# A two-layer decoder on one core: two norms moved to VectorE, TensorE waits left out, dummy matmuls added, all engines reordered

## The edit

Four things are changed at once. `x0_norm` and `x1_norm` leave ScalarE: VectorE computes `(y_ - mean) * rstd` in one operation, and GpSimd makes no `shift` for these two. A table, `COVERED`, names for each TensorE stage the waits, and the range of tiles, that earlier waits already hold in the new order; those waits are not issued. Fourteen steps `warm0` to `warm13` of four bfloat16 matmuls with 512 columns each go into PSUM banks that nothing reads: three lie among the first tile's steps, eleven among the last tile's, the last of them between its `x1_out` and its `x1_turn_h`. The order on every engine and most PSUM banks are new.

```diff
+WARMS = [f"warm{n}" for n in range(14)]
+SETUP_STAGES += WARMS
...
-START = (0, 2211, 4419, 6627, 8835, 11044, 13250, 15463, 17672, 19878, 22086, 24292, 26502, 28713, 30926,
...
+START = (0, 2310, 4622, 6939, 9254, 11568, 13881, 16193, 18513, 20823, 23137, 25450, 27763, 30077, 32387,
+         34700)
...
+    PE=dict(v_bias=0, turn_up0=46719, l0_project=46970, turn_up1=47483, cproj_bias=48628, x0_kv=48970,
+        l0_lat=49033, turn_up2=49231, l0_latent=49337, l0_scores=49406, warm0=49541, l0_mix0=49962,
...
+        x1_up2=56738, x1_down=56807, x1_down2=56831, f1_turn_x=58175, f1_out=58541, warm3=85795, warm10=85984,
+        warm8=86226, warm9=86436, warm4=86928, warm6=87464, warm11=87994, warm13=88007, warm12=89137,
+        warm7=90215, warm5=90664),
...
+        x0_attend=72759, x0_affine=72865, x0_norm=73097, f0_quant=73298, f0_scale=73400, f0_level=73418,
...
+        x1_affine2=79174, x1_norm=79228, f1_quant=79300, f1_scale=79310, f1_level=79410, f1_out=80405),
...
-NEW_X = ["l0_norm", "x0_norm", "f0_norm", "l1_norm", "x1_norm", "f1_norm"]
+NEW_X = ["l0_norm", "f0_norm", "l1_norm", "f1_norm"]
+CENTERED = ["x0_norm", "x1_norm"]
 AFFINES = ["x0_affine", "x1_affine1", "x1_affine2"]
-PLAIN = ["l0_out", "x0_affine", "f0_down", "l1_out", "x1_affine2", "f1_out"]
+PLAIN = ["l0_out", "f0_down", "l1_out", "f1_out"]
...
+COVERED = {
+    ("f0_turn_h2", "dequant"): (0, 16), ("f0_turn_x", "free.xt"): (0, 3),
+    ("f0_turn_x", "l1_spread.iv"): (0, 16), ("f0_up", "free.s0"): (0, 16), ("f0_up", "x1_up.h0"): (0, 16),
+    ("f0_up2", "f0_turn_x.xt"): (0, 16), ("f1_out", "f1_turn_x.xt"): (0, 14), ("f1_out", "free.o"): (14, 16),
...
+    ("x1_up", "x1_turn_h.xt"): (0, 15), ("x1_up2", "free.h1"): (0, 15), ("x1_up2", "l1_back.yb"): (0, 16),
+    ("x1_up2", "x1_turn_h.xt"): (0, 16), ("x1_value", "free.y"): (0, 16), ("x1_value", "x1_mix0.t0"): (0, 16),
+    ("x1_value", "x1_mix0.t1"): (0, 16), ("x1_value", "x1_mix0.t2"): (0, 16),
+    ("x1_value", "x1_values.v"): (0, 16), ("x1_values", "came_ctx"): (0, 16),
+}
...
+        def normed(engine, i, name, b):
+
+            if name in NEW_X:
+                engine.wait_ge(x_new, at("ACT", i, NEW_X, name, b))
+            else:
+                engine.wait_ge(centered, at("DVE", i, CENTERED, name, b))
...
-                "l0_norm": norm("l0_norm", "l0_out"), "x0_norm": norm("x0_norm", "x0_affine"),
+                "l0_norm": norm("l0_norm", "l0_out"),
                 "f0_norm": norm("f0_norm", "f0_down"), "l1_norm": norm("l1_norm", "l1_out"),
-                "x1_norm": norm("x1_norm", "x1_affine2"), "f1_norm": norm("f1_norm", "f1_out"),
+                "f1_norm": norm("f1_norm", "f1_out"),
...
+            def center(stage, of):
+                def f(i, b):
+                    dve.wait_ge(rooted, at("POOL", i, NORMS, of, b))
+                    if stage == "l0_norm":
+                        dve.wait_ge(stored[b], came_by(i, 1, 1))
+                    dve.tensor_scalar(x_[:, b, :], y_[:, b, :], mean_var[:, b, 0:1], rstd[:, b:b + 1],
+                                      ALU.subtract, ALU.mult).then_inc(centered, 1)
...
+                "x0_norm": center("x0_norm", "x0_affine"), "x1_norm": center("x1_norm", "x1_affine2"),
...
+            def covered(stage, i, b, name):
+
+
+                first, last = COVERED.get((stage, name), (0, 0))
+                return i is not None and first <= i * GROUP + b < last
+
+            def need(stage, i, b, name, signal, value):
+                if not covered(stage, i, b, name):
+                    pe.wait_ge(signal, value)
+
+            def need_empties(stage, i, keys):
+                wait_empties(pe, i, [key for key in keys if not covered(stage, i, key[1], key[0] + "." + key[2])])
+
             def free(i, key, moved=()):
 
                 k, n = place(i, key)
-                wait_empties(pe, i, [m for m in moved if place(i, m)[0] != k])
+                need_empties(key[0], i, [m for m in moved if place(i, m)[0] != k])
                 if n > 0:
-                    pe.wait_ge(empty[k], n)
+                    if i is None or not covered(key[0], i, key[1], "free." + key[2]):
+                        pe.wait_ge(empty[k], n)
                     before_ = OCCUPANT[k, n - 1]
                     if before_[0] == "l0_lat" and k < 3:
                         last = WHERE["l0_lat", before_[1], "s3"]
-                        pe.wait_ge(empty[last[0]], last[1] + 1)
+                        if i is None or not covered(key[0], i, key[1], "l0_lat.s3"):
+                            pe.wait_ge(empty[last[0]], last[1] + 1)
                 return bank[k]
...
+            def warm(name):
+                def f(i, b):
+                    dst = free(None, "p_" + name)
+                    for n in range(3):
+                        ins = mm(dst[:, :], ident_bf, bcst[:, P:P + 512])
+                    filled(ins, None, "p_" + name)
+                    emptied(mm(dst[:, :], ident_bf, bcst[:, P:P + 512]), None, "p_" + name)
+                return f
...
-                pe.wait_ge(came_xT[b % 2], came_by(i, b // 2 + 1, 2))
+                need("l0_project", i, b, "came_xT", came_xT[b % 2], came_by(i, b // 2 + 1, 2))
...
-                wait_empty(pe, i, ("l0_project", b, "qk"))
+                need_empties("l0_lat", i, [("l0_project", b, "qk")])
...
-                pe.wait_ge(x_new, at("ACT", i, NEW_X, norm, b))
+                if not covered(stage, i, b, "normed"):
+                    normed(pe, i, norm, b)
```

More of the change, by code:

```diff
@@ L64 @@
 """.split()
+WARMS = [f"warm{n}" for n in range(14)]
+SETUP_STAGES += WARMS
 PIECES = ("up0", "up1", "up2", "down0", "down1", "last")
-START = (0, 2211, 4419, 6627, 8835, 11044, 13250, 15463, 17672, 19878, 22086, 24292, 26502, 28713, 30926,
-         33136)
+START = (0, 2310, 4622, 6939, 9254, 11568, 13881, 16193, 18513, 20823, 23137, 25450, 27763, 30077, 32387,
+         34700)
 SLOTS = dict(
[L71 to L102, removed]
-)
@@ L104 @@
-BANKS = {"p_g": 4, "p_qk0": 6, "p_qk1": 5, "p_v": 6, "l0_project.qk": 6, "l0_v.v": 6, "l0_lat.s0": 0,
[7 rows of a table removed]
+    PE=dict(v_bias=0, turn_up0=46719, l0_project=46970, turn_up1=47483, cproj_bias=48628, x0_kv=48970,
+        l0_lat=49033, turn_up2=49231, l0_latent=49337, l0_scores=49406, warm0=49541, l0_mix0=49962,
+        l0_mix1=49974, l0_mix2=50034, l0_mix3=50047, l0_v=50248, l0_spread=50402, l0_value=50452, l0_out=50506,
+        wo_bias=50595, x0_mix=50765, turn_down1=50922, x0_turn_x=50950, x0_project=50983, turn_last=51064,
+        x0_attend=51228, f0_turn_x=51816, f0_up=51894, f0_up2=51999, warm2=52365, f0_turn_h=52561,
+        f0_turn_h2=52692, f0_down=52717, f0_down2=52719, l1_turn_x=53061, l1_project=53061, l1_scores=53178,
+        l1_mix0=53630, l1_mix2=53645, l1_mix1=53646, l1_mix3=53650, x1_keys=53691, l1_spread=53714,
+        l1_value=53754, l1_ma=53789, l1_back=53930, l1_ma_value=53970, l1_out=54202, x1_turn_x=54455,
+        x1_project=54505, x1_scores=54722, x1_values=55089, x1_mix0=55411, x1_mix1=55419, x1_mix2=55456,
+        x1_mix3=55482, x1_spread=55582, x1_value=55595, warm1=55638, x1_out=55675, x1_turn_h=56012, x1_up=56276,
+        x1_up2=56738, x1_down=56807, x1_down2=56831, f1_turn_x=58175, f1_out=58541, warm3=85795, warm10=85984,
+        warm8=86226, warm9=86436, warm4=86928, warm6=87464, warm11=87994, warm13=88007, warm12=89137,
+        warm7=90215, warm5=90664),
@@ new lines @@
+    DVE=dict(quant_up0=0, columns=51, round_up0=1994, v_bias=4636, quant_up1=10992, round_up1=65248,
+        quant_up2=67188, round_up2=69169, x0_kv=70544, l0_rope=70758, cproj_bias=71147, quant_down0=71260,
+        l0_peaks=71293, l0_scores=71395, round_down0=71550, quant_down1=71873, l0_inv=71896, round_down1=72105,
+        l0_back=72348, l0_out=72348, quant_last=72426, x0_mix=72467, round_last=72572, wo_bias=72732,
+        x0_attend=72759, x0_affine=72865, x0_norm=73097, f0_quant=73298, f0_scale=73400, f0_level=73418,
+        x1_mask=73664, f0_gate=73770, f0_gate2=73864, h_quant=73869, h_scale=73946, h_level=74038,
+        f0_down=74558, l1_project=74805, l1_scores=74839, l1_peaks=75026, l1_inv=75337, l1_back=75428,
+        x1_keys=75429, l1_below=75579, l1_ma=75613, l1_e=75693, l1_ma_back=75780, l1_out=76065, x1_peaks=76782,
+        x1_scores=76840, x1_inv=77005, x1_back=77268, x1_out=77357, x1_affine1=77413, x1_down=78747,
+        x1_affine2=79174, x1_norm=79228, f1_quant=79300, f1_scale=79310, f1_level=79410, f1_out=80405),
@@ new lines @@
+    ACT=dict(turn_up0=0, l0_project=127, turn_up1=170, turn_up2=1756, l0_latent=2481, l0_exp3=2576,
+        l0_exp0=2634, l0_exp1=2742, l0_exp2=2743, l0_copy1=2799, l0_copy0=2826, l0_v=2975, l0_spread=3049,
+        l0_norm=3624, turn_down1=3680, x0_turn_x=4082, x0_project=4325, turn_last=4558, f0_turn_x=4862,
+        f0_up=4890, f0_turn_h=5200, f0_turn_h2=5330, f0_norm=5589, l1_turn_x=5611, l1_project=5948, l1_ka=6234,
```

(70 more changed lines are left out.)

## The program it belongs to

```python
# L0_attn: latent causal attention with rope, 16 heads
# L0_xattn: linear cross attention on ctx, then its own layer norm with gamma and beta
# L0_ffn: gated FFN, FP4 block quantisation of inputs and weights (256 -> 704 -> 256)
# L1_attn: causal attention plus a second, "moving average" attention on its errors
# L1_xattn: softmax cross attention, layer norm, ReLU FFN (256 -> 1024 -> 256), layer norm
# L1_ffn: linear layer on FP6 block-quantised inputs and weights
def _layernorm(x, axis=-1, eps=1e-05):
    m = jnp.mean(x, axis=axis, keepdims=True)
    v = jnp.var(x, axis=axis, keepdims=True)
    return (x - m) / jnp.sqrt(v + eps)

x = _layernorm(x + _L0_attn_ref(x, ...), axis=-1)
x = _layernorm(x + _L0_xattn_ref(ctx_1024, x, ...), axis=-1)
x = _layernorm(x + _L0_ffn_ref(x, ...), axis=-1)
x = _layernorm(x + _L1_attn_ref(x, ...), axis=-1)
x = _layernorm(x + _L1_xattn_ref(x, ctx_1024, mask, ...), axis=-1)
x = _layernorm(x + _L1_ffn_ref(x, ...), axis=-1)
```

## The kernel as it stood

| what | before |
|---|---|
| median of 3 runs | 1012.51 us |
| profiled execution, own time | 1009.19 us |
| span of its instructions | 1007.4 us |
| TensorE matmuls busy | 855.5 us (85%) |
| TensorE weight loads busy | 678.3 us (67%) |
| VectorE busy | 751.0 us (75%) |
| ScalarE busy | 656.1 us (65%) |
| GpSimd busy | 302.0 us (30%) |
| mean granted TensorE clock | 0.941 |
| chain that ended last | PE 54%, DVE 25%, ACT 10%, POOL 6%, issue 5% |

### Profiler output for the unedited kernel

The page is one execution under the profiler, slowest core; times in us unless marked ns, Lnnn a source line. Parts: engine busy times, 40 slices in busy tenths (PEclk is TensorE's granted clock), DMA queues, the critical chain, the costliest instruction groups (busy, mean ns, idle before and its releaser), DMA issues.

```text
span 1007.4 us, 30406 instructions
## 1 busy us (share of the span) xinstructions
PE 855.5 (85%) x11854; PEld 678.3 (67%) x11854; DVE 751.0 (75%) x1885; ACT 656.1 (65%) x2539; POOL 302.0 (30%) x586
## 2 busy tenths in 40 slices
PE   5476778999999999989898989999998989887753
PEld 4354566777777777767676867777677768665642
DVE  7976585878787878878787879687878778575342
ACT  3324568595959595967778695959594867727341
POOL 0121212233333343333323323333333332222121
PEclk9778899999999999999999999999999999888876
DMA  9200300000000000000000000000000000000000
GB/s 325 106 6 1 96 1 26 1 16 7 26 7 26 8 22 6 11 22 18 16 18 15 8 26 7 26 7 26 7 24 4 17 11 7 10 6 7 7 7 5
DMA packets 24445, 24.92 MB, mean 25 GB/s; under 512 B 2304, under 2 KB 22640, under 8 KB 24176
## 3 DMA queue, kind: packets, MB, share of 16 engines
q1 hardware_dynamic: 24304, 22.98, 7.0%
HBM read 18.80 MB, written 2.10 MB: 21 GB/s over the span
## 4 chain that ended last, share of the span: by engine, by line
PE 54%; DVE 25%; ACT 10%; POOL 6%; issue 5%; DMA 1%; DVEq 0%; SPq 0%; POOLq 0%
PE bank L1197 27%; PE s_tile L1197 22%; DVE peak L977 5%; DVE rope_ L969 4%; ACT prob L711 4%; POOL rstd L578 3%; PE bank L1309 2%; ACT k_ L744 2%; DVE stats L928 2%; PE bank L1398 2%; DVE y_ L952 2%; DVE y_ L955 2%; POOL var_eps L576 1%; ACT x_ L759 1%; DVE cross_ L1030 1%
## 5 line engine op out<-in xcount | busy, mean ns | idle before, releaser
L711 ACT ACTIVATE prob<-s_tile,low 128x128 f32<-128x128 f32 x768 | 271.9, 401 | 15.3 <-DVE low L982 15.2
L711 ACT ACTIVATION_READ_ACCUMULATOR prob<-s_tile,low 128x1 f32 x768 | 185.4, 241 | 0.0
L977 DVE TENSOR_REDUCE peak<-s_tile 128x4 f32<-128x512 f32 x192 | 122.8, 681 | 26.4 <-PE s_tile L1197 26.4
L576 POOL TENSOR_TENSOR var_eps<-mean_var,rsq 128x1 f32<-128x1 f32 x144 | 31.2, 217 | 300.7 <-DVE mean_var L930 299.5
L650 ACT ACTIVATE probT<-bank 128x512 f32<-128x512 f32 x192 | 99.6, 616 | 10.3 <-PE bank L1398 9.6
L759 ACT ACTIVATE x_<-y_,shift,rstd 128x256 f32<-128x256 f32 x96 | 56.8, 606 | 62.6 <-POOL shift L584 62.4
L650 ACT ACTIVATE xt_<-bank 128x256 f32<-128x256 f32 x80 | 30.9, 386 | 98.8 <-PE bank L1309 98.0
L613 POOL TENSOR_TENSOR k_<-q_,q_scale 128x256 f32<-128x256 f32 x32 | 19.8, 617 | 216.2 <-DVE q_ L1078 216.2
L1398 PE MATMUL bank<-cst,prob 32*128 32x32 f32 x3072 | 62.5, 226 | 25.0 <-ACT prob L711 11.0
L578 POOL TENSOR_TENSOR rstd<-var_eps,rsq 128x1 f32<-128x1 f32 x144 | 80.2, 557 | 11.3
L1398 PEld LDWEIGHTS bank<-cst,prob 32*128 32x128 f32 x3072 | 55.3, 140 | 38.1 <-ACT prob L711 22.9
(11 more groups left out here) (191 smaller groups left out, 2008.3 us busy)
## 6 DMA issues: line engine op xcount, KB each, us to landing
xtin<-in_xT SPq DMA_DIRECT2D x16, 128.0 KB, 6.4
next_<-in_x SPq DMA_DIRECT2D x16, 128.0 KB, 7.1
ct_<-in_ctxT SPq DMA_DIRECT2D x16, 128.0 KB, 7.8
w<-in_w SPq DMA_DIRECT2D x2, 1024.0 KB, 10.0
out<-x_ SPq DMA_DIRECT2D x16, 128.0 KB, 1.7
next_<-x_ SPq DMA_DIRECT2D x16, 127.0 KB
rowt<-in_rows SPq DMA_DIRECT2D x1, 1664.0 KB, 8.8
w<-in_gate_up SPq DMA_DIRECT2D x2, 512.0 KB, 6.3
```

Source lines behind the costliest of these rows:

```text
L576: pool.tensor_tensor(var_eps[:, b:b + 1], mean_var[:, b, 1:2], rsq[:, 0:1], ALU.add) .then_inc(eps_in, 1)
L711: ins = act.activation(prob[:, r, c * P:(c + 1) * P], bank[r][:, c * P:(c + 1) * P], ACT.Exp, scale=SCALES[layer], bias=low[:, b, at0:at0 ...
L977: dve.tensor_reduce(peak[:, b, 4 * r:4 * r + 4], rows4(src[:, :]), AX_X, ALU.max)\
```

## Expected

The prediction took TensorE to set the pace in mid run and a single chain of the tiles' work at the end. Its terms, 12 + 2 + 1 = 15 us off 1012.5, gave 997.5 us, likely between 980 and 1018.

## Measured

Run time went down by 3.6%.

The changed kernel takes 976.16 us in the median (973.4 to 977.09), against 1012.03 us for the kernel before in the same comparison; the ratio is 0.9635, with a 95% interval of 0.9603 to 0.9667. Each profile shows one execution; that of the changed kernel is the fastest of its four, so a difference between two profiles can be a few us off the difference of the medians.

The account below looks back on a forecast made before the run.

Parts of the forecast that it names:

- the new order: Order of steps on the engines: counted as nothing, because no profile row prices it.
- the waits left out: On TensorE's queue, weight loads idle for nothing but issue, about 61 us at full clock; a fifth, 12 us, expected back.
- the clock: Last two stretches: full TensorE clock saves 7.8 us as a bound; 2 us net taken, nothing at the start.
- the norms: Two norms moved from ScalarE to VectorE: nearly free mid-run, about 0.5 us saved each at the end, 1 us together.
- The rival of the forecast: VectorE's extra 0.9 us a tile enters TensorE's path over 16 tiles: about 1024 us; chance of slower 0.23.

Follow-up runs that it names:

- run 293: Not a run label: 293 counts the separate TensorE waits, 399 against 106, that the middle gains when the changed kernel issues every wait again; 984.52 us.

## Review

### Why the forecast had the direction right and less than half of the size

The forecast took off 12 us for the waits left out, 2 for the clock and 1 for the norms, 15 us in all, and nothing for the new order; 36 us were measured.

**The main cause of the gain is the new order with its PSUM banks, and the forecast had set it to nothing.** With the norms on ScalarE, every wait issued and no dummies, the new order alone takes 993.32 us, a ratio of 0.9826 (0.9769 to 0.9883) to the kernel before, which is 17.5 us of the 36. The drain, from the store of the twelfth output to the end, is the largest part of that: 170.4 us before, 159.8 us with the new order alone, 10.6 us of the 17.8 us by which that profile is shorter. The middle of the run, from the first store to the eighth, gained only 1.4 us in 375. The step that failed was to count the new order as nothing because no row priced it. The profile did show where there was room: in the drain the matmuls were busy 121.5 of 170.4 us at a granted clock of 0.82, so TensorE was idle for 49 us. In the middle it was idle for 27 of 375 us, and there the order found little. Order and banks were not tried apart.

**The order gains at an equal clock too.** That it only keeps the clock up was its strongest rival. With dummy matmuls in both orders, the kernels take 1009.71 and 988.56 us; the drain takes 164.2 us in the old and 154.8 us in the new one, at clocks of 0.90 and 0.89. Of these 9.4 us, 6.2 are less idle time of TensorE (43.4 and 37.2 us). Without dummies it looks different, and there a part by way of the clock can't be ruled out: of the 10.6 us by which the drain is shorter with the new order alone, 7.5 are shorter busy time of as many matmuls (121.5 and 114.0 us, clock 0.82 and 0.84), and only 3.1 are less idle time (48.9 and 45.8 us). On the chain that ended last, without dummies, the last tile passes its second self-attention 4.6 us faster, 31.9 against 36.5 us. In the new order the output projection of tile 14's cross-attention stands ahead of the mixes of tile 15's second self-attention, in the old one behind them; that this move is the one that counts is argued from the tables and was not tried alone.

**The waits left out: right mechanism, forecast 12 us, measured 8.** With every wait issued again the changed kernel takes 984.52 us, a ratio of 0.9712 against 0.9635. The forecast took a fifth of the time in which weight loads stood still for nothing but issue. Most of that time is not the separate waits: between 300 and 700 us it was 40.8 us before, 32.2 in the changed kernel and 43.8 with the waits issued again. The better unit is the instruction: a separate wait takes 51 ns on TensorE's queue, and the trace has 978 of them before and 269 after. In the middle of the run 293 of these, 14.9 us at 51 ns each, lengthened it by 4.3 us, from 369.4 to 373.7; the rest of their length does not show in the time. The Trainium skill, in "Perfetto Trace Analysis", section "Identifying Dependency Chains", says that instructions that wait on several engines may get separate semaphore instructions ahead of them with the additional conditions. The trace agrees: these are the 978 and 269 instructions.

**The clock: right mechanism, forecast 2 us, measured 5.5.** Without the dummies the changed kernel takes 981.72 us, a ratio of 0.9689 against 0.9635, and all but 1.3 us of the difference between the two profiles, 9.5 us, lies in the drain, 158.3 against 150.1 us. The forecast looked at the last 57 us only, and took the dummies to stop before the last stretch. They paid mostly ahead of it: from 850 to 925 us the granted clock is 1.00 with the dummies and 0.86, 0.93 and 0.86 without. In the profile of the kernel before, the clock row already stands at eight tenths well ahead of the end.

**The norms: nothing contradicts the forecast.** The forecast was about 1 us in all, free in the middle. With the norms back on ScalarE in a fitting place, the kernel takes 976.19 us, a ratio of 0.9647 against 0.9635: 1.2 us, which the intervals don't tell from nothing. That the middle pays nothing is shown: it takes 369.3 us with the norms back and 369.4 with them moved. What the ends gain is open: the drain is 5.1 us longer with the norms back (155.2 against 150.1 us), but these profiles are that kernel's slowest execution and the changed kernel's fastest. VectorE's operation took 0.42 us where 0.44 us was the bound. From GpSimd's power to the next VectorE step the chain is now 0.47 us (958.70 to 959.17), where the kernel before needed 1.02 us (994.02 to 995.04) with the norm on ScalarE.

**The rival of the forecast, that VectorE's extra 0.9 us a tile lands on TensorE's path and gives 1024 us, did not happen.** VectorE's busy time in the middle rose from 305.8 of 375.0 us to 312.3 of 369.4 us, and the tiles came faster; moving the norms back did not shorten that stretch (369.3 us).

**The sum.** Order 17.5, waits 8, dummies 5.5 and norms 1 us make 32 of 36 us; the rest is within the intervals, about 4 us for the waits and for the dummies, over 5 for the norms and near 6 for the order, and is given to none of them; whether the parts also help one another is not shown. Without the order the forecast's terms, 15 us, stand against 14.5 us measured: two errors, in the waits and the clock, cancelled, which was luck.

### What to carry to other kernels

Before a new order is set to nothing, split the run by the stores of its outputs and look at each part's idle time and clock: in the middle, where the limiting engine was busy for 93% at full clock, the new order gave 1.4 us of 375, and in the drain, where it was busy for 71% at 0.82, it gave ten of 170. Count separate wait instructions on the limiting queue and expect a part of their length back, not all of it. A kernel that undoes one piece of a tuned order by hand must be compared with its neighbours tile by tile: one place that slipped behind another step in three tiles of sixteen cost 3 us and looked like the effect under study.

### What the hardware showed that was not expected

Fourteen short runs of dummy matmuls, with a median of 379 ns for a matmul in most banks, shortened the run although they stand in the queue of the limiting engine: with them the drain has 1359 matmuls in place of 1323 and is 8.2 us shorter in the profiles (the medians differ by 5.5 us), while the clock stays at 2.4 GHz from 850 to 925 us. The matmuls are busy for 115.05 us of that drain and for 114.81 us of the one without dummies: what the dummies take, the others give back. In the old order the same dummies shortened the drain by 6.2 us and the whole run by only 0.19% (0.03 to 0.35% by the interval of its ratio); in its profile the time to the first store was 3.9 us longer, and whether the early dummies did that is not shown.
